# Decoder on one core: router, gates and experts of the two mixture layers put into one block

### What does this kernel compute?

```python
xt = x.reshape(-1, D)
logits = xt @ Wr + br                      # 8 experts
top_vals, top_idx = jax.lax.top_k(logits, 2)
mask = ...                                 # True at the two chosen
gate = jax.nn.softmax(jnp.where(mask, logits, -jnp.inf), axis=-1)
h = jax.nn.relu(jnp.einsum('td,edh->teh', xt, W1) + b1)      # hidden width 512
y = jnp.einsum('teh,ehd->ted', h, W2) + b2
out = jnp.einsum('ted,te->td', y, gate)
```

### Which lines change?

The gates' function is gone as a block of its own. Its work stands in the experts' block: TensorE computes the logits (bank 6) and goes on with expert 0; VectorE ranks meanwhile; the Exp stands ahead of ScalarE's third chunk; TensorE turns the gates (bank 7, four column groups of 32 rows, matmuls against the identity in place of transposes) after expert 0's first down matmuls. VectorE does the copies out of PSUM, in two parts, and the store is four DMAs. The weights of expert 0 are loaded in the norm's block, those of expert 1 at the start of the experts' block. The order of the experts is unchanged.

```diff
@@ -1634,62 +1634,6 @@
     own(dve.tensor_scalar(mask, rank, 1.5, None, ALU.is_lt))
 
 
-def gates_to_dram(k, st, wr, br, lower8, gates_dram):
...
 def mixture(k, name, experts, func, gates_name):
 
 
@@ -1697,7 +1641,18 @@
     shared = experts == 9
     gates_dram = nc.dram_tensor(gates_name, (8, T), F32).ap()
     PACK = FF + FC * D + FC + 1
+    E = 8
+    J = T // D
+    EP = 32
+    LOGIT_BANK, GATE_BANK = 6, 7
     with ExitStack() as st:
+        l = k.sb(st, "logits", [D, J, EP])
+        gr = k.sb(st, "greater", [D, J, E, E])
+        eq = k.sb(st, "equal", [D, J, E, E])
+        rk = k.sb(st, "rank", [D, J, E])
+        mk = k.sb(st, "mask", [D, J, E])
+        mx = k.sb(st, "top", [D, J])
+        gt = k.sb(st, "gates_t", [D, 4 * D])
         wr = k.sb(st, "router", [D, 8])
         br = k.sb(st, "router_b", [D, 8])
         lower8 = k.sb(st, "lower", [D, 64])
@@ -1708,8 +1663,8 @@
         norm_and_load(k, [
             (wr[:, :], k.dram[name + "_r"]),
             (br[:, :], k.dram[name + "_br"]),
-            (lower8[:, :], k.dram["lower8"])])
-        gates_to_dram(k, st, wr[:, :], br[:, :], lower8[:, :], gates_dram)
+            (lower8[:, :], k.dram["lower8"]),
+            (wp[:, 0, :], k.dram[name + "_e"][0:D, :])])
 
         def over_experts(eng, body):
             for e in range(3):
@@ -1720,9 +1675,11 @@
             for e in range(7, experts):
                 body(e, e % 2)
 
-        names = ("weights_in0", "weights_in1", "gate_in0", "gate_in1", "up_ready", "hidden_ready", "down_ready", "down_read", "own_s")
-        with signals(nc, *names) as (weights_in0, weights_in1, gate_in0, gate_in1, up_ready, hidden_ready, down_ready, down_read, own_s), \
-                nc.Block() as block:
+        names = ("gap_set", "logits_ready", "shifted", "exp_done", "gates_ready", "turned", "moved", "stored",
+                 "weights_in0", "weights_in1", "gate_in0", "gate_in1", "up_ready", "hidden_ready", "down_ready", "down_read", "own_s")
+        with signals(nc, *names) as (gap_set, logits_ready, shifted, exp_done, gates_ready, turned, moved, stored,
+                                     weights_in0, weights_in1, gate_in0, gate_in1, up_ready, hidden_ready, down_ready, down_read,
+                                     own_s), nc.Block() as block:
             weights_in, gate_in = (weights_in0, weights_in1), (gate_in0, gate_in1)
 
             def w1(par, f):
@@ -1743,12 +1700,24 @@
 
             @block.sync
             def _(sp):
+                def store_gates():
+                    sp.wait_ge(moved, 2)
+                    for g in range(4):
+                        n = min(4, J - g * 4) * D
+                        sp.dma_start(gates_dram[:, g * 4 * D:g * 4 * D + n], gt[EP * g:EP * g + E, 0:n]).then_inc(stored, 16)
+                    sp.wait_ge(stored, 64)
+
                 def body(e, par):
 
                     if since(e, 2):
                         sp.wait_ge(down_ready, (e - 1) * NCH)
                         sp.wait_ge(down_read, (e - 1) * NCH)
-                    sp.dma_start(wp[:, par, :], k.dram[name + "_e"][bass.ds(e * D, D), :]).then_inc(weights_in[par], 16)
+                    if known_zero(e):
+                        sp.sem_inc(weights_in[par], 16)
+                        sp.dma_start(wp[:, 1, :], k.dram[name + "_e"][D:2 * D, :]).then_inc(weights_in[1], 16)
+                        store_gates()
+                    elif not isinstance(e, int) or e > 1:
+                        sp.dma_start(wp[:, par, :], k.dram[name + "_e"][bass.ds(e * D, D), :]).then_inc(weights_in[par], 16)
                     if shared:
                         if not known_zero(e):
                             sp.dma_start(gb[:, par, :], bcast(gates_dram[bass.ds(e - 1, 1), :], 0, D)).then_inc(gate_in[par], 16)
@@ -1756,8 +1725,28 @@
                         sp.dma_start(gb[:, par, :], bcast(gates_dram[bass.ds(e, 1), :], 0, D)).then_inc(gate_in[par], 16)
                 over_experts(sp, body)
 
+            @block.gpsimd
+            def _(pool):
+                pool.memset(l[:, :, E:EP], 0.0).then_inc(gap_set, 1)
+
             @block.tensor
             def _(pe):
+                def logits():
+                    for j in range(J):
+                        mm = pe.matmul(k.bank(LOGIT_BANK, j * E, (j + 1) * E), k.xn[:, j * D:(j + 1) * D], wr[:, :], start=True,
+                                       stop=True)
+                    mm.then_inc(logits_ready, 1)
+
+                def turn_gates():
+                    pe.wait_ge(gap_set, 1)
+                    pe.wait_ge(gates_ready, 1)
+                    for jj in range(4):
+                        for g in range(4):
+                            if g * 4 + jj < J:
+                                mm = pe.matmul(k.bank(GATE_BANK, jj * D, (jj + 1) * D, p0=EP * g, p1=EP * g + EP),
+                                               l[:, g * 4 + jj, :], k.ident[:, :], start=True, stop=True)
+                    mm.then_inc(turned, 1)
+
                 def up(e, par, c):
                     if c == 0:
                         pe.wait_ge(weights_in[par], turn(e, par) * 8)
@@ -1769,8 +1758,11 @@
 
                 def body(e, par):
                     if known_zero(e):
+                        logits()
                         up(e, par, 0)
                     for c in range(NCH):
+                        if known_zero(e) and c == 1:
+                            turn_gates()
                         if c + 1 < NCH:
                             up(e, par, c + 1)
                         elif not isinstance(e, int) or e + 1 < experts:
@@ -1789,6 +1781,9 @@
             def _(act):
                 def body(e, par):
                     for c in range(NCH):
+                        if known_zero(e) and c == 2:
+                            act.wait_ge(shifted, 1)
+                            act.activation(l[:, :, 0:E], l[:, :, 0:E], ACT.Exp).then_inc(exp_done, 1)
                         for f in range(FC):
                             act.wait_ge(up_ready, (e * NCH + c) * FC + (f + 1))
 
@@ -1800,8 +1795,28 @@
             @block.vector
             def _(dve):
                 own = Chain(dve, own_s)
+                lg = l[:, :, 0:E]
+                top = bcast(mx[:, :].rearrange("p (j a) -> p j a", a=1), 2, E)
+
+                def gates():
+                    dve.wait_ge(logits_ready, 1)
+                    own(dve.tensor_tensor(lg, k.bank(LOGIT_BANK, 0, J * E).rearrange("p (j e) -> p j e", e=E),
+                                          bcast(br[:, :].rearrange("p (a e) -> p a e", a=1), 1, J), ALU.add))
+                    own(dve.tensor_reduce(mx[:, :], lg, AX.X, ALU.max))
+                    top2_mask(own, dve, lg, lower8[:, :], gr[:, :, :, :], eq[:, :, :, :], rk[:, :, :], mk[:, :, :])
+                    dve.tensor_tensor(lg, lg, top, ALU.subtract).then_inc(shifted, 1)
+                    dve.wait_ge(exp_done, 1)
+                    own(dve.tensor_tensor(lg, lg, mk[:, :, :], ALU.mult))
+                    own(dve.tensor_reduce(mx[:, :], lg, AX.X, ALU.add))
+                    own(dve.reciprocal(mx[:, :], mx[:, :]))
+                    dve.tensor_tensor(lg, lg, top, ALU.mult).then_inc(gates_ready, 1)
+                    dve.wait_ge(turned, 1)
+                    dve.tensor_copy(gt[:, 0:2 * D], k.bank(GATE_BANK, 0, 2 * D)).then_inc(moved, 1)
+                    dve.tensor_copy(gt[0:3 * EP, 2 * D:4 * D], k.bank(GATE_BANK, 2 * D, 4 * D, p1=3 * EP)).then_inc(moved, 1)
 
                 def body(e, par):
+                    if known_zero(e):
+                        gates()
                     own.restart()
                     for c in range(NCH):
                         dve.wait_ge(down_ready, e * NCH + (c + 1))
```

### What does the profiler show before the change?

How to read it: one execution, slowest core, us unless ns; L and a number is a source line. 1 busy time by engine, 2 the same in 40 slices (tenths; PEclk the granted TensorE clock), 3 DMA queues, 4 the chain that set the end, 5 groups by cost and what they waited for, 6 DMA issues and landing times. The chain is left out here.

```text
span 4338.0 us, 78772 instructions
## 1 busy us (share of the span) xinstructions
PE 3725.6 (86%) x29271; PEld 2326.6 (54%) x29271; DVE 2322.0 (54%) x4867; ACT 1830.8 (42%) x2761; POOL 1368.7 (32%) x868
## 2 busy tenths in 40 slices
PE   6998984169978999798699899999999978888788
PEld 2676763035456777453455455655556545555544
DVE  3778785821264555322898345555455455544633
ACT  4665651044443444344421344444444345555522
POOL 0554541000020000000565267676676722111200
PEclk8999995679989999899999899999999989999899
DMA  1222210001103333110000000000000000000077
GB/s 53 65 70 59 70 49 6 0 19 54 43 1 83 86 85 86 47 54 27 1 1 1 24 23 16 21 17 16 21 16 21 1 9 8 8 8 5 1 188 166
DMA packets 51607, 165.48 MB, mean 38 GB/s; under 512 B 18842, under 2 KB 20701, under 8 KB 51341
## 3 DMA queue, kind: packets, MB, share of 16 engines
q1 hardware_dynamic: 51469, 163.69, 13.6%
HBM read 162.41 MB, written 1.22 MB: 38 GB/s over the span
## 5 line engine op out<-in xcount | busy, mean ns | idle before, releaser
L1302 DVE TENSOR_REDUCE max_parts<-ps 112x3 f32<-112x1500 f32 x256 | 440.5, 1721 | 503.9 <-PE ps L1128 503.9
L1071 POOL TENSOR_TENSOR added_probs<-added_probs,probs_t 125x1792 f32<-125x1792 f32 x128 | 509.6, 3981 | 53.9 <-ACT probs_t L1279 44.3
L1279 ACT ACTIVATE probs_t<-ps 125x1792 f32<-125x1792 f32 x192 | 319.6, 1665 | 471.5 <-PE ps L1154 471.5
L1128 PE MATMUL ps<-keys_t,q_masked 32*112 32x500 f32 x1536 | 279.2, 617 | 42.4 <-DVE max_parts L1302 30.4
L1151 PE MATMUL ps<-q_masked,keys_t 32*125 32x224 f32 x3072 | 297.4, 369 | 1.9 <-ACT probs_t L1279 0.4
L2688 POOL TENSOR_SCALAR scores<-scores,top 112x1500 f32<-112x1500 f32 x32 | 178.1, 5565 | 305.0 <-DVEq L2913 305.0
L1797 ACT ACTIVATE hidden<-ps,expert_w 128x448 f32<-128x448 f32 x272 | 172.3, 634 | 240.1 <-PE ps L1768 217.3
L2428 POOL TENSOR_TENSOR faded<-state,work 128x256 f32<-128x256 f32 x112 | 125.5, 1121 | 446.8 <-issue 353.4
L1154 PE MATMUL ps<-neg_max_rows,ones 1*125 1x224 f32 x3072 | 260.8, 349 | 0.0
L1768 PE MATMUL ps<-x_norm,expert_w 128*128 128x448 f32 x544 | 220.0, 549 | 16.4 <-DMA expert_w<-in_L1f_e 8.4
L1151 PEld LDWEIGHTS ps<-q_masked,keys_t 32*125 32x125 f32 x3072 | 171.4, 181 | 96.2 <-issue 51.4
(11 more groups left out here) (464 smaller groups left out, 7632.1 us busy)
## 6 DMA issues: line engine op xcount, KB each, us to landing
ctx_t<-in_ctx_t SPq DMA_DIRECT2D x64, 562.5 KB, 4.2
ctx_cols<-in_ctx_t SPq DMA_DIRECT2D x64, 562.5 KB, 4.5
ctx_r<-in_ctx_r SPq DMA_DIRECT2D x64, 509.2 KB
ctx_rows<-in_ctx_r SPq DMA_DIRECT2D x32, 509.2 KB
gate_rows<-gates_l SPq DMA_DIRECT2D x16, 896.0 KB, 5.4
expert_w<-in_L0f_e SPq DMA_DIRECT2D x9, 514.5 KB, 3.6
expert_w<-in_L1f_e SPq DMA_DIRECT2D x8, 514.5 KB, 3.7
ctx_r<-in_ctx_r SPq DMA_DIRECT2D x64, 59.1 KB
```

The costliest lines, as they stand in the source:

```text
L1071: pool.tensor_tensor(added[:, :, :, :], before, pt[:, u % 3], ALU.add).then_inc(units_added, 1)
L1128: mm = pe.matmul(k.bank(MAX_BANK + i % 3, 0, K3, p1=R), qm[group(g), par, at:at + R], kt[group(g), par, c * K3:(c + 1) * K3], start=True, ...
L1279: act.activation(pt[:, u % 3], score_banks(), ACT.Exp).then_inc(exp_done, 1)
L1302: dve.tensor_reduce(parts[:, par, 3 * w:3 * w + 3], k.ps[0:R, MAX_BANK:MAX_BANK + 3, 0:K3], AX.X, ALU.max).then_inc(tops_read, 1)
```

### How fast was the old version?

| what | value |
|---|---|
| median of 3 runs | 4344.0 us |
| profiled execution: its own time, its span | 4339.81 us, 4338.0 us |
| mean granted TensorE clock | 0.928 |
| PE, DVE, ACT, POOL busy | 86%, 54%, 42%, 32% |
| layer 2: last logits matmul to first expert matmul | 941.79 to 961.36 us: 19.6 us |
| layer 5: the same | 1786.82 to 1806.71 us: 19.9 us |
| VectorE's gate arithmetic, layer 2: first to last instruction | 941.83 to 950.11 us |

### Did it help?

The edit cost 1.4% of the run time.

The kernel takes 4401.9 us after the change (median of 4 runs, 4395.08 to 4408.25), against 4343.93 us before: 1.0136 times the time before (95% interval 1.012 to 1.0153). It is slower by 58 us, where 4315 us was forecast. The profiled execution has a span of 4404.8 us, 66.8 us more than before.

A forecast was written before the change was run, and what follows sets the result against it. Nothing overlaps between logits and expert 0 in layers 2 and 5, TensorE waiting on VectorE's gate work, store and weights; 39.5 us gained less 6.4 for turning and 4 for a wait gives 29 off 4344: 4315 us, range 4303 to 4328.

The forecast's parts named there:

- the sum: Whole kernel: 39.5 us gained less 6.4 for turning and 4 for a wait, 29 us off 4344, thus 4315 us.
- The two gaps between the logits and the expert's first matmul: Layers 2 and 5: gaps of 19.6 and 19.9 us vanish as expert 0 starts right behind the logits, 39.5 us off.
- Turning the gates on TensorE: Both mixture layers: 14 turning matmuls in TensorE's stream cost 3.2 us each time at full clock, 6.4 in all.
- The expert's slow start at half clock: Expert 0's first matmuls: the logits do not raise the clock, so the slow start of 4.4 us stays, no gain.
- No wait for the gates in layer 2: TensorE reaches the turning some 11 us after the logits; gates need 8.4 us and two table loads, so no wait.
- A wait of 4 us for the gate rows in layer 5: Gated expert 0: rows come 25 to 28 us after the logits, TensorE wants the bank at about 24, stands some 4.
- The way to slower that was named: Expert 0 in both mixtures wholly at half clock, 48 us instead of 26, adding 22 each: 4359 us; slower given 0.03.

### Why was the prediction wrong?

**The main cause.** The change lengthens TensorE's instruction stream by 50 instructions ahead of layer 7, the attention with 16 heads. TensorE's code is loaded in pieces of 256 instructions (16 KB). Layer 7's loop of 1636 instructions lay in eight pieces before and after the change, but it reached 11 instructions into the eighth before and 61 after. In the new place the branch back to the loop's start took 3.3 to 3.7 us in 9 of 13 passes, in place of 0.2, and the clock then stood at half for 10 to 34 us. Layer 7 went from 1089.1 to 1188.9 us. This is shown from both sides: the kernel before with nothing but 50 idle instructions more took 4447.4 us against 4340.6, and the kernel after with 206 idle instructions, which bring the loop back to its old place within a piece, took 4302.2 us. With 256 idle instructions, one whole piece, the kernel before stayed at 4343.4 us. With 106, which put the loop of the kernel after into seven pieces, no branch waited and it took 4312.9 us.

**The step that failed: the sum.** The prediction took 29 us off 4344, all of it from the two mixture layers, and put every other layer at nothing without a reason. The two mixtures did gain, 18.2 and 18.7 us in the traces. Layer 7 gave back 99.8 us, and that term was missing.

**The two gaps between the logits and the expert's first matmul come off (39.5 us).** Right. The expert's first matmul follows the logits at once in both layers.

**Turning the gates on TensorE costs 3.2 us each time.** Too much: it took 1.07 us. That figure has the 28 instructions one after the other, at twice the pace of the transposes before, which started one every 213 ns at half clock. In the trace they start in threes and fours, 6 to 7 ns apart, one such set every 109 ns: they go into four column groups. The Trainium skill, "TensorEngine Tiling (Array Packing)", section "Key Properties", says that different tiles of the array can load weights and multiply in parallel, and the trace agrees by these starts.

**The expert's slow start at half clock stays.** Right: in layer 2 the logits ran at 0.50 and the expert's first 4.1 us at 0.60. In layer 5 the logits ran at 0.51, and so did the expert's first 4.3 us.

**No wait for the gates in layer 2.** Nearly: TensorE stood 0.61 us for them, because VectorE waited 3.3 us for the Exp, which came behind two chunks of ScalarE's work and a table load.

**A wait of 4 us for the gate rows in layer 5.** It did not come. The rows were there 20.1 us after the logits, not 25 to 28: the turning ended 12.3 us after them and not 15, from the first store's issue to the gate rows' issue passed 2.4 us and not 3.7, and the rows landed in some 4.6 us. The wait that did not come (4 us) and the two quicker turnings (4.3 us) come to 8.3 us, about what the mixtures gained above the forecast (36.9 us in place of 29).

**The way to slower that was named.** Wrong place. The prediction saw TensorE at half clock through expert 0, for 4359 us. (Its 48 us for expert 0 are right for 64 instructions of 0.75 us, two for each of the 32 matmuls, and not for 32 of 0.75 us.) In the trace of layer 2 the clock was 1.00 from 950.8 us on, 4.1 us into that expert. Half clock was indeed what cost most, but in layer 7 and behind a wait for code: of the 101.2 us that the 14 passes lost, 73.9 are TensorE busy longer with the same 11,152 matmul instructions, and 27.3 are idle time.

What stays open is why the wait comes in some passes and not in others. Each of the 20 branches that waited, in three kernels, had a code load that began 1.4 to 2.9 us ahead of it, and none of the 71 quick ones in the seven kernels had one begun nearer than 7 us. That this load overwrites the loop's first piece fits, but is not shown, and what starts it in some passes alone is not known. The counts are: none of 13 branches waited with 11 instructions in the eighth piece, 3 with 29, and 9 or 8 with 61. The first layer's 4.5 us more were not followed up; the kernel before shows them too with 50 or 256 idle instructions more (871.0 and 870.9 us), and not with 18 (866.8 us). Nor were shifts of a few us in other layers.

### What carries over to other kernels?

Before a sum is closed, look in the profile for a long hardware loop behind the edit and count its instructions on each engine: this one, with 1636 on TensorE, went from 1089 to 1189 us because code far ahead of it grew by 50 instructions. When a layer that nobody touched changes its time, compare the number of code loads (81 and 162 here) and the longest branch (0.2 and 3.7 us) in the two profiles before looking for anything else. The cure is cheap: idle instructions in a stage where that engine waits anyway moved the loop (206 took the kernel from 4401.9 to 4302.2 us). A loop that is shorter by 100 instructions, 1536, would lie in seven pieces wherever it starts. That it would then never wait is an estimate from the one loop in seven pieces, none of whose 13 branches waited, and was not tried.

### What did the runs show of the hardware?

- TensorE ran a loop of 1636 instructions without a single code load in passes 2 to 14, both when it lay in seven pieces of 16 KB and when it reached 11 instructions into an eighth. Eight pieces are the 128 KiB that the Trainium skill's page "Runtime: NRT & Kernel Launch", section "Instruction fetch mechanics", gives for TensorE. The same section speaks of a window of two pages that a branch must stay in; here the measurement decides otherwise for TensorE, as branches from the eighth piece back into the first took 0.2 us.
- A branch waited when, and only when, a code load had begun 1.4 to 2.9 us ahead of it (20 of 20; none of the 71 that took 0.2 us).
- The cost differs from pass to pass and from one execution to the next. The kernel before moved by 18 instructions gave single runs from 4338.1 to 4389.0 us, while the kernel after with 206 idle instructions more stayed within 4300.7 to 4310.6 us. A wide spread of one kernel's times can be the sign of such a loop.
- A wait of some 3 us for code costs more in clock than in standing still: 27.3 us of idle time against 73.9 us of slower matmuls over the 14 passes of the loop.
